# Ending a turn's gathered part at destination 110 instead of 125, with 30 and 38 edge tiles instead of 34 and 34

## What was changed

The border between the gathered and the dense part of a turn moves from destination 125 to 110 of the turn's 250. The gathered part then has 30 tiles of edges a turn (in five rounds of 6, before 7, 7, 7, 7, 6), each with a one-hot of 110 columns instead of 125. The dense part covers 140 destinations, begins at group 11 instead of 12 and has 70 weighted steps instead of 63. The edge attributes are loaded as 30 and 38 tiles, 68 in all as before. The two results of a turn no longer coincide with its two blocks of 125, so both are put into one 250 column buffer, turned together at group 12 of the next turn and normalised at groups 16 to 23, where the first block was turned at group 23 and normalised from group 5 before. In the part ahead of the turns a few small VectorE operations are added (capacity checks of both parts and thresholds at the new borders) and one small load is dropped.

```diff
-BT = 34
-BE = BT * P
+GT = 30
+AT = 38
+BT = GT + AT
...
-SPLIT = BN // (2 * OG)
-FT = BN // 2
+FT = 55
+MID = BN // (2 * OG)
+SPLIT = FT // OG
+FD = 2 * FT
 DT = BN - FT
-LG = 7
-LR = -(-BT // LG)
+LG = 6
+LR = -(-GT // LG)
...
-ODDAT = {g: (6 * (g - 3) - max(0, g - 8), 6 * (g - 2) - max(0, g - 7)) for g in range(3, 12)}
+ODDAT = {g: (6 * (g - 2) - max(0, g - 7), 6 * (g - 1) - max(0, g - 6)) for g in range(2, 11)}
...
-        W = sb("W", [P, NB, BN], F32, lay0)
+        W = sb("W", [P, NB, 2 * DT], F32, lay0)
...
             def weights_of_edges(i, r):
-                    ins = e.tensor_scalar(OHW[:, t, :], iota_f[:, 0:BN], dlc[:, t:t + 1], pac[:, 0, t:t + 1], ...)
+                    ins = e.tensor_scalar(OHW[:, t, 0:FD], iota_f[:, 0:FD], dlc[:, t:t + 1], pac[:, t:t + 1], ...)
...
             def build_turn(i, first=False, last=False):        # VectorE
-                    if g == 5 and not first:
-                        rows_stats(i - 1, 0)
-                    if g == 11 and not first:
-                        rows_done(i - 1, 0)
-                    if g == 16 and not first:
-                        rows_stats(i - 1, 1)
-                    if g == 22 and not first:
-                        rows_done(i - 1, 1)
+                    if g in (16, 17) and not first:
+                        rows_stats(i - 1, g - 16)
+                    if g in (21, 23) and not first:
+                        rows_done(i - 1, (g - 21) // 2)
...
             def odd_rows(i, h0, h1):                            # TensorE
-                    ins = e.matmul(PS[0:D, 7, 320:320 + BN], Y[:, h, :], W[0:BN, h, :], ...)
+                    ins = e.matmul(PS[0:D, 7, 320:320 + 2 * DT], Y[:, h, :], W[0:BN, h, :], ...)
-            def odd_turned(i):
-            def even_turned(i):
+            def turn_rows(i):
+                e.wait_ge(even_flat, i + 1)
                 e.wait_ge(odd_flat, i + 1)
+                need(e, even_taken, i)
                 need(e, odd_taken, i)
+                for b in range(2):
+                    ins = e.matmul(PS[0:BN, 7, b * D:(b + 1) * D], wide[:, b * BN:(b + 1) * BN], ident_f[0:D, 0:D], ...)
+                ins.then_inc(turned, 1)
             def even_rows(i, r):
-                    ins = e.matmul(PS[0:D, 6, 0:BN], G[:, t, :], OHW[:, t, :], start=t == 0, stop=t == BT - 1)
+                    ins = e.matmul(PS[0:D, 6, 0:FD], G[:, t, :], OHW[:, t, 0:FD], start=t == 0, stop=t == GT - 1)
...
                     if g == SPLIT + 1 and not first:
-                        odd_turned(i - 1)
-                    if g == 17 and not last:
+                        turn_rows(i - 1)
+                    if g == 18 and not last:
                         turn_keys(i + 1)
-                    if g == 23:
-                        even_turned(i)
```

More of the change, by code:

```diff
@@ L26 @@
 KW = NB * WN
-BT = 34
-BE = BT * P
+GT = 30
+AT = 38
+BT = GT + AT
+GE = GT * P
+AE = AT * P
 TAIL = E - (E // P) * P
@@ L179, in build @@
         degc = sb("degc", [BN, 2, NTB], F32)
-        wide = sb("wide", [D, 2, BN], F32)
+        wide = sb("wide", [D, 2 * BN], F32)
         degs = sb("degs", [BN, NB, NTB], F32)
@@ L201, in build @@
         RC = sb("RC", [BN, NB], F32)
[L203 to L206, removed]
+        srcc = sb("srcc", [P, 2, GT], I32)
+        dstc = sb("dstc", [P, GT], I32)
+        dlc = sb("dlc", [P, GT], F32)
+        pac = sb("pac", [P, BT], F32)
         KS = sb("KS", [BN, P], I32)
@@ L250, in build @@
             room = sb("room", [P, 1024], F32, lay0)
-            ea = sb("ea", [P, 2, BT, D], F32, lay0)
-            G = sb("G", [P, BT, D], F32, lay0)
+            ea = sb("ea", [P, BT, D], F32, lay0)
+            G = sb("G", [P, GT, D], F32, lay0)
         ring = sb("ring", [P, 2 * CH, UC], BF16)
@@ L283, in build @@
         every = EW[:, 2, 0:TCOLS * P]
+        spans = [slice(0, GT), slice(GT, BT)]
         masks = [marks[:, c, :] for c in range(SCOLS)]
@@ L316, in build @@
         key_made, key_tr, keys_out, kpf_used = sem("key_made"), sem("key_tr"), sem("keys_out"), sem("kpf_used")
-        odd_summed, odd_flat, odd_done, odd_taken = sem("odd_summed"), sem("odd_flat"), sem("odd_done"), sem("odd_taken")
-        even_flat, even_done, even_taken = sem("even_flat"), sem("even_done"), sem("even_taken")
+        odd_summed, odd_flat, odd_taken = sem("odd_summed"), sem("odd_flat"), sem("odd_taken")
+        even_flat, even_taken, turned = sem("even_flat"), sem("even_taken"), sem("turned")
         dot_ready = sem("dot_ready")
@@ L355, in cnt_after @@
         def cnt_after(g):
-            return g + 1 + (1 if g >= SPLIT else 0)
+            return g + 1 + (1 if g >= MID else 0)
         def tiles_of(r):
-            return min(LG, BT - r * LG)
+            return min(LG, GT - r * LG)
         def batch(n):
@@ L419, in _ @@
             step(e.tensor_copy(thr[:, :], thr_i[:, :]))
+            step(e.tensor_tensor(T3[:, 2, 0:P], every[:, WGRP * P:TCOLS * P], ident_f[:, :], ALU.mult))
+            step(e.tensor_reduce(thr[:, WGRP:TCOLS], T3[:, 2, 0:P], AX, ALU.add))
             e.wait_ge(in_samp, 16)
@@ L459, in _ @@
             step(e.tensor_copy(starts[:, :], below[:, :]), False)
-            step(e.tensor_scalar(bstart[:, :], below[:, WGRP:TCOLS], float(E - BE), None, ALU.min))
+            step(e.tensor_scalar(bstart[:, :], below[:, WGRP:TCOLS], float(E - AE), None, ALU.min))
             V["starts"] = st.now
@@ L504, in dot @@
                 e.wait_ge(ea_in[b], 16 * have)
-                half = BT // 2
-                for t in range(0, BT, half):
-                    ins = e.tensor_tensor(ea[:, b, t:t + half, :], ea[:, b, t:t + half, :],
+                half = (AT if b else GT) // 2
+                for t in (spans[b].start, spans[b].start + half):
+                    ins = e.tensor_tensor(ea[:, t:t + half, :], ea[:, t:t + half, :],
                                           psw[:, :].unsqueeze(1).to_broadcast([P, half, D]), ALU.mult)
@@ L512, in _ @@
             dot(1, 1)
-            dotr(e.tensor_reduce(pac[:, 1, :], ea[:, 1, :, :], AX, ALU.add))
+            dotr(e.tensor_reduce(pac[:, spans[1]], ea[:, spans[1], :], AX, ALU.add))
             dot(0, 1)
-            dotr(e.tensor_reduce(pac[:, 0, :], ea[:, 0, :, :], AX, ALU.add))
+            dotr(e.tensor_reduce(pac[:, spans[0]], ea[:, spans[0], :], AX, ALU.add))
             e.wait_ge(win_in, 16 * WGRP)
@@ L533, in _ @@
             step(e.tensor_reduce(over[0:TURNS, 4:5], gaps[:, 2, 0:BN], AX, ALU.add))
+            for k, (a, b, most) in enumerate(((0, FD, GE), (FD, 2 * BN, AE))):
+                step(e.tensor_scalar(gaps[:, 2, k:k + 1], ST[:, a:a + 1], float(E - AE), None, ALU.min))
+                step(e.tensor_tensor(gaps[:, 2, k:k + 1], ST[:, b:b + 1], gaps[:, 2, k:k + 1], ALU.subtract))
+                step(e.tensor_scalar(gaps[:, 2, k:k + 1], gaps[:, 2, k:k + 1], float(most), 0.0, ALU.subtract, ALU.max))
+            step(e.tensor_tensor(over[0:TURNS, 3:4], gaps[:, 2, 0:1], gaps[:, 2, 1:2], ALU.add))
             e.wait_ge(turned_all, 1)
-            turned = PS[:, 0, 0:6 * TURNS].rearrange("p (k i) -> p k i", i=TURNS)
+            table = PS[:, 0, 0:6 * TURNS].rearrange("p (k i) -> p k i", i=TURNS)
             step(e.memset(first_k[:, :], 0), False)
             step(e.memset(first_p[:, :], 0))
-            step(e.tensor_copy(first_k[:, 0:TURNS], turned[0:BN, 0, :]), False)
-            step(e.tensor_copy(first_p[:, 0:TURNS], turned[0:DT, 1, :]))
+            step(e.tensor_copy(first_k[:, 0:TURNS], table[0:BN, 0, :]), False)
+            step(e.tensor_copy(first_p[:, 0:TURNS], table[0:DT, 1, :]))
             step(e.tensor_copy(kidx[:, :], first_k[:, 0:1]), False)
@@ L542, in _ @@
             V["index"] = st.now
-            step(e.tensor_copy(ends[:, :, :], turned[0:BN, 2:4, :]), False)
+            step(e.tensor_copy(ends[:, :, :], table[0:BN, 2:4, :]), False)
             for b in range(2):
-                step(e.tensor_scalar(RC[:, :].rearrange("p (i b) -> p i b", b=2)[:, :, b], turned[0:BN, 4 + b, :], 1.0, None, ALU.max))
+                step(e.tensor_scalar(RC[:, :].rearrange("p (i b) -> p i b", b=2)[:, :, b], table[0:BN, 4 + b, :], 1.0, None, ALU.max))
             step(e.reciprocal(RC[:, :], RC[:, :]), False)
-            e.wait_ge(next_in, 32)
+            e.wait_ge(next_in, 16)
             step(e.tensor_tensor(nxt[:, 0:WGRP], nxt[:, 0:WGRP], below[:, 0:WGRP], ALU.subtract), False)
-            step(e.tensor_copy(total[0:NB, 0:1], bstart[0:NB, :]))
-            step(e.tensor_tensor(nxt[0:NB, WGRP:TCOLS], nxt[0:NB, WGRP:TCOLS], total[0:NB, 0:1], ALU.subtract), False)
+            e.wait_ge(dve_step, st.now)
             step(e.tensor_scalar(nxt[:, 0:WGRP], nxt[:, 0:WGRP], float(WE), 0.0, ALU.subtract, ALU.max))
-            step(e.tensor_scalar(over[0:NB, 3:4], nxt[0:NB, WGRP:TCOLS], float(BE), 0.0, ALU.subtract, ALU.max), False)
             step(e.tensor_reduce(over[:, 2:3], nxt[:, 0:WGRP], AX, ALU.add), False)
@@ L602, in dot_of @@
```

(85 more changed lines are left out.)

1 line of the change is left out of this document (removed).

## The program it belongs to

```python
feat = weight * cj                                   # weight is x
pa = jax.nn.sigmoid(review_feat @ ps_w.T)            # one number an edge
msg = pa * feat[src]
h = jax.ops.segment_sum(msg, dst, num_segments=weight.shape[0])
x = _layernorm(x + h * ci, axis=-1)
# the layers behind it sum x[src] by dst (one also x[dst] by src), multiply by small matrices, normalise
```

## The kernel as it stood

| | us |
|---|---|
| median of 3 runs | 2290.47 (2289.0 to 2292.77) |
| profiled execution, its own time | 2290.58 |
| its span | 2289.0 |
| mean granted TensorE clock over the span | 0.931 |
| start of the first and of the 25th turn on VectorE (the cast into `kl`, L676) | 135.4 and 1442.8 |
| last 30 us of the build part: TensorE on the last turn's W and Y | 1493 to 1508 |
| first streamed adjacency matmul (L1709) | 1518.4 |

### Profiler output for the unedited kernel

The page is one execution under the profiler, slowest core; times in us unless marked ns, Lnnn a source line. Parts: engine busy times, 40 slices in busy tenths (PEclk is TensorE's granted clock), DMA queues, the critical chain, the costliest instruction groups (busy, mean ns, idle before and its releaser), DMA issues.

```text
span 2289.0 us, 56168 instructions
## 1 busy us (share of the span) xinstructions
PE 1910.0 (83%) x17365; PEld 1420.7 (62%) x17365; DVE 1742.8 (76%) x4662; ACT 1199.0 (52%) x2702; POOL 1090.0 (48%) x946
## 2 busy tenths in 40 slices
PE   1038888888888888888888888889999999999998
PEld 1027777777777777777777777755555555555555
DVE  5779999999999999999999999835567654444322
ACT  0026776776776676677667767746656500011111
POOL 3637777777777777777777777500000000000001
PEclk9999988888888898888988989989999999999999
DMA  4424344444444444444444444357676698888984
GB/s 118 111 59 123 118 120 119 130 128 121 127 130 129 120 120 119 122 134 121 136 128 122 119 120 119 93 217 285 259 274 255 238 322 287 283 271 244 297 284 144
DMA packets 235425, 387.18 MB, mean 169 GB/s; under 512 B 63091, under 2 KB 172170, under 8 KB 228585
## 3 DMA queue, kind: packets, MB, share of 16 engines
q1 hardware_dynamic: 202918, 352.42, 45.5%
q0 software_dynamic: 32448, 34.04, 8.0%
HBM read 299.84 MB, written 86.43 MB: 169 GB/s over the span
## 4 chain that ended last, share of the span: by engine, by line
PE 40%; DVE 26%; issue 13%; POOL 12%; DMA 4%; ACT 4%; DVEq 1%; SPq 0%; ACTq 0%; POOLq 0%
PE PS L1709 26%; POOL G L964 11%; DVE KWH L652 5%; DVE OHW L668 5%; DVE KOH L642 4%; PE PS L1589 3%; DVE LOH L642 3%; DVE ea L605 3%; PE PS L1692 2%; PE PS L1613 2%; PE PS L1566 2%; PE PS L1579 2%; DMA PW<-pa_dram,pidx 2%; ACT spare L1468 1%; PE PS L1569 1%
## 5 line engine op out<-in xcount | busy, mean ns | idle before, releaser
L964 POOL DMA_INDIRECT G<-y_dram,srcc x850 | 985.5, 1159 | 318.7 <-issue 257.2
L1709 PE MATMUL PS<-ring,XB 125*128 125x500 fp8e4 (+1 forms) x3250 | 694.8, 369 | 3.6 <-DMA ring<-at_dram 3.6
L1347 ACT ACTIVATE pairs<-PS 128x500 fp8e4<-128x500 f32 (+1 forms) x650 | 394.7, 616 | 368.9 <-PE PS L1569 225.0
L1709 PEld LDWEIGHTS PS<-ring,XB 125*128 125x128 f16 x3250 | 318.9, 99 | 318.0 <-issue 7.4
L1566 PE MATMUL PS<-KOH,LOH 128*128 128x100 f16 x3125 | 394.0, 227 | 145.1 <-DVE KWH L652 88.3
L1566 PEld LDWEIGHTS PS<-KOH,LOH 128*128 128x128 f16 x3125 | 258.2, 108 | 232.6 <-issue 142.0
L1052 POOL DMA_DIRECT2D out<-OUTS x12 | 15.9, 1323 | 794.9 <-DVE OUTS L881 740.0
L1589 PE MATMUL PS<-W,Y 125*64 125x125 f32 x2500 | 344.3, 290 | 0.0
L1376 ACT ACTIVATE pairs<-PS 125x1024 fp8e4<-125x1024 f32 (+1 forms) x350 | 325.2, 929 | 24.1 <-PE PS L1579 22.6
L1589 PEld LDWEIGHTS PS<-W,Y 125*64 125x64 f32 x2500 | 289.5, 147 | 23.8 <-issue 2.7
L642 DVE TENSOR_TENSOR LOH<-iota_key,kl 128x640 f16<-128x640 f16 x625 | 301.3, 482 | 0.0
(11 more groups left out here) (217 smaller groups left out, 1723.5 us busy)
## 6 DMA issues: line engine op xcount, KB each, us to landing
ring<-at_dram SPq DMA_DIRECT2D x240, 640.0 KB, 5.4
ea<-edge_attr SPq DMA_DIRECT2D x52, 1088.0 KB
at_dram<-pairs SPq DMA_DIRECT2D x50, 800.0 KB
a_dram<-pairs SPq DMA_DIRECT2D x50, 768.0 KB
ring<-a_dram SPq DMA_DIRECT2D x60, 640.0 KB, 4.8
G<-y_dram,srcc POOLq DMA_INDIRECT x850
ring<-at_dram SPq DMA_DIRECT2D x20, 320.0 KB, 3.4
a_dram<-pairs SPq DMA_DIRECT2D x50, 32.0 KB
```

The lines of the kernel that those rows point to most:

```text
L964: e.indirect_dma_start(out=to, out_offset=None, in_=table, in_offset=bass.IndirectOffsetOnAxis(ap=index, axis=axis)).then_inc(s, 16)
L1347: e.activation(to, frm, ACT.Copy, scale=CSC, saturate=False).then_inc(cnt_out, 1)
L1709: ins = e.matmul(sums, XB[:, PLANE[p], h, 0:P], moving, start=h == 0, stop=h == NB - 1)
```

## Expected

With VectorE and GpSimd nearly full in the turns, GpSimd stops limiting and VectorE can't follow; 0.5 us of VectorE work, 0.3 of waits and 0.2 of looser coupling make 25 us, less 2 and 1.7 at the ends: 2269 us, range 2251 to 2286.

## Measured

Faster: a run takes 0.75% less time than it did.

| | before | after |
|---|---|---|
| median, us | 2289.73 (2287.38 to 2292.77, 4 runs) | 2272.36 (2271.84 to 2273.82, 4 runs) |
| ratio, 95% interval | | 0.9925 (0.9909 to 0.9941) |
| profiled execution, its own time, us | 2290.58 | 2273.82 |
| its span, us | 2289.0 | 2272.2 |
| mean granted TensorE clock | 0.931 | 0.928 |

The changed kernel is 17.4 us faster by the medians. The spans differ by 16.8 us, and the starts in the table divide that: the work ahead of the turns +0.1, the 24 turn lengths from the first to the 25th start 1307.4 to 1288.2 us, -19.2 (54.48 to 53.68 us a turn), the last turn with the hand-over to the sweeps 75.6 to 79.1 us, +3.5, the sweeps 770.6 to 769.4 us, -1.2.

What follows compares the result with a forecast made beforehand.

Steps and rivals of the forecast that it cites:

- GpSimd's saving: In the 25 turns: 4 of 34 gathers fewer save GpSimd 6.1 us a turn, 153 us in all, which VectorE can't follow.
- The saving on one-hots: VectorE in the turns: 30 weighted one-hots instead of 34, each some 16 ns shorter, save 1.5 us a turn.
- The products of count one-hots and edge weights: VectorE in the turns: these products, 9.4 us a turn, grow by 70/63, 1.0 us more.
- the dot products: VectorE in the turns: they stay at 68 tiles.
- The freed GpSimd: In the turns: the wait for gathered weights vanishes, 0.3 us a turn, plus 0.2 for a less tightly coupled GpSimd.
- TensorE was forecast 0.9 us a turn longer: TensorE in the turns: saves 2.0 us on gathered tiles, pays 1.7 for W times Y and 1.2 for weighted matmuls; fits idle time.
- That TensorE paces and its extra work comes on top: Rival for the turns: TensorE paces the groups, its 0.9 us comes on every turn, 2317 us; chance of slower 0.09.
- The ends: Outside the repeating turns: work ahead some 2 us longer, and the last turn's bare W times Y 1.7 us.

## Review

### Why the prediction was right

The kernel took 2272.4 us where 2269 were forecast, in a range of 2251 to 2286. The main cause is that VectorE paces the 25 turns (the loop that builds the first layer's sums and the adjacency matrix) and has a little less to do in each, while GpSimd, close behind it, was relieved enough to stay out of its way. In 24 turns VectorE's busy time fell by 18.3 us (1248.4 to 1230.1) and the turns by 19.2 (1307.4 to 1288.2); VectorE's idle time hardly moved (59.0 to 58.1). Three runs bear this out. With 4 of 34 gathers a turn left out and nothing else, the old kernel gained 10 us, where GpSimd as the bottleneck would have had to give the whole gain, 17 us or more. With 4 of 34 one-hots left out on VectorE it gained 19.5. With 4 of 30 left out in the changed kernel, VectorE's busy time fell by 21.8 us and the turns by 16.4.

That the sum came so close is in part luck. The forecast had a turn shorter by 1.0 us, 0.5 from VectorE's work and 0.5 from its waits. Measured were 0.80, of which 0.76 from work and 0.04 from idle time: one half was put too low, the other too high.

- GpSimd's saving can't be taken up. Forecast: 153 us less of gathers and issue, of which almost nothing arrives. Shown: GpSimd's busy time fell by 95.6 us in 24 turns, its wait for TensorE to release gathered tiles rose from 58.8 to 166.9. The load forecast for GpSimd, 52.2 us a turn, counted 61.5 us of such waits as its own and left out its two key gathers; by busy time and issue it was 51.4 before and 46.1 after.
- The saving on one-hots was mis-sized. Forecast: 4 fewer, and the 30 others 16 ns shorter each for their 15 fewer columns, 1.5 us a turn. No row showed the 16 ns. Shown: the group of one-hots gave 25.1 / 24 = 1.05 us a turn, and its mean stayed, 218.6 / 816 = 268 ns before and 193.5 / 720 = 269 ns after. The narrower form did gain, but 7 ns and not 16 (median record 339 to 332 ns, shortest 325 to 318), and about a third of the runs of six took 0.11 to 0.15 us longer than the others, which used it up. This term was too high by some 0.5 us a turn or 12 us. In VectorE's own busy time it was worth less still: with just those 4 of 34 one-hots left out in the old kernel, their group fell by 24.9 us and the engine's busy time by 21.5.
- The products of count one-hots and edge weights in the dense part cost 22.9 / 24 = 0.95 us a turn, as forecast (1.0), and the dot products that reduce the edge attributes, 68 tiles a turn in both, stayed, as forecast (236.4 and 235.4 us).
- Made up elsewhere: the scaling of finished rows takes 196 instead of 338 ns, 6.5 us in 24 turns, in its new place, and neighbouring operations overlap by 5.8 us more. Neither was in the forecast. It is the place that shortens the scaling, as it took 195 ns also with the 4 gathers put back into the changed kernel, while the old kernel with 4 gathers fewer still took 288. What in the old place lengthens it stays open.
- The freed GpSimd was to give 0.5 us a turn through its waits. Shown: VectorE's wait for the gathered weights did end from 260 us on (5.7 us before), but in the first turns it grew from 1.4 to 5.4 us, so that it fell only from 7.1 to 5.4 in all, and VectorE's whole idle time by 0.9. The old kernel with four gathers fewer did lose 7.1 us of idle time, so the effect exists; in the changed kernel VectorE has about as much idle time again, some of it short waits for TensorE (3.3 us, before 0.2) and for its own last result in the scaling (7.3 us, before 5.3).
- TensorE was forecast 0.9 us a turn longer, and harmless. Its three changed groups came out at +1.24 (W times Y), +1.68 (weighted) and -2.33 us (gathered) a turn, 0.6 in sum, and its busy time, which counts overlapping matmuls once, did not grow (1083.1 to 1073.1 us in the 24 turns). That TensorE paces and its extra work comes on top, 2317 us, did not come true.
- The ends: +2 us ahead of the turns were forecast and +0.1 came; +1.7 in the last turn were forecast, and +3.5 came between the last turn's start and the sweeps. Of these about 1.1 us are W times Y, as I estimate; the rest stays open. In the chain of waits of the kernel before, 14 of its 100 matmul records in the last turn took 1.65 us:

```profile
1506.65 1.65 PE PS L1589 x14
```

and in the changed one 1.81:

```profile
1489.68 1.81 PE PS L1592 x14
```

What the forecast did not see is how much the lighter GpSimd is needed. With the 4 gathers a turn put back, all in the last round or one in each of the first four, the changed kernel took 2337.9 and 2340.3 us, 65 us and more above itself, where the same four gathers are worth 10 us in the old kernel. VectorE then waited 70 us for the gathered weights. GpSimd's busy time and issue had grown to 54.0 us a turn, over VectorE's 51.3, as the two key gathers of a turn took 4.2 us together instead of the 2.4 of the old kernel, and its row gathers 16.6 us more in 24 turns. So the gain is VectorE's in size, but it is there only because GpSimd gave up four gathers in the same change: the new order of work, with the old load on GpSimd, is 46 us slower than the kernel before.

### What to carry to other kernels

Where two engines are both about 95% full (here 95.5% and 94.4%, GpSimd's issue time counted), take the saving from the fuller one's busy time over whole periods of the loop, and give the other engine's relief the size of the wait that it ends, not of its busy time. Price a narrower operation from two rows of different width, by their shortest and median records: here 15 columns of 125 were worth 7 ns, and the mean hid even that. And look at where a forecast's halves went, as two errors can cancel in its sum. A change of order can be harmless only beside the relief that came with it, which shows when the relief alone is taken back.

### What the runs showed of the hardware

The f32 one-hot on VectorE (a tensor_scalar with two operations from and to SBUF) has a record of 325 ns at its shortest and 339 in the median at 125 columns, 318 and 332 at 110. Six back to back took 1.61 us at 125 columns and 1.57 at 110, or 1.68 to 1.72 in a third of the cases.

A gather's record on GpSimd is 0.94 us at its shortest, and some are far longer. The longest in the changed kernel with the 4 gathers put back, in its timeline of GpSimd (start, us, operation [idle before]):

```profile
887.44 0.94 POOL L974 DMA_INDIRECT G<-y_dram,srcc  x1 [0.31 <-issue]
888.69 4.35 POOL L974 DMA_INDIRECT KS<-src_p,kidx  x1 [0.30 <-issue]
893.34 0.94 POOL L974 DMA_INDIRECT PW<-pa_dram,pidx  x1 [0.30 <-issue]
```

and VectorE in the same run and time:

```profile
887.72 0.41 DVE L656 TENSOR_TENSOR KOH<-iota_key,kl 128x500 f16<-128x500 f16 x1
888.05 0.48 DVE L656 TENSOR_TENSOR LOH<-iota_key,kl 128x640 f16<-128x640 f16 x1
888.45 0.74 DVE L666 TENSOR_TENSOR KWH<-KOH,ph 128x500 f16<-128x500 f16 x2
...
891.23 0.74 DVE L666 TENSOR_TENSOR KWH<-KOH,ph 128x500 f16<-128x500 f16 x2
891.88 1.71 DVE L682 TENSOR_SCALAR OHW<-iota_f,dlc,pac 128x110 f32<-128x110 f32 x6
```

From 887.7 to 891.9 us VectorE runs three groups of f16 tensor_tensor operations without a break, and the gather that began in them ends only 1.2 us into the one-hots behind them. The change made this stretch longer: group 11 now has weighted products and no longer has the finished rows' small operations. Whether that is what lengthens the key gathers was not tried, and spans on GpSimd are rough; a gather beside the same kind of products in a later group took 1.09 us. Nor does it take the change: in the kernel before with 4 gathers fewer and VectorE's order as it was, the first key gather took 2.55 us in the mean instead of 1.31.

The Trainium skill (SBUF — State Buffer, section "Who interferes with whom") says that a VectorE tensor_scalar can enter a mode that takes the port pair it shares with GpSimd, when its operands allow it, and that the one that comes later then blocks; a tensor_tensor with both inputs in SBUF contends with a GpSimd instruction that reads SBUF, not with one that only writes it. On the first part the trace shows no long block: in the changed kernel a gather from 797.27 us on lay within a run of six one-hots (796.62 to 798.31 us) and took 0.99 us, 0.05 above the shortest. That run of one-hots took 1.69 us instead of 1.57, so a short block on VectorE's side isn't excluded. The 4.35 us beside tensor_tensor operations would be in line with the second part if the gather reads its index list, which lies in SBUF, in that time, which no run shows; the 1.09 us are not in line with it.
